# New orders on every engine, zero multiplications from the start, and the first chunk of x in one transfer

## The chip, the cores and the metric

The kernel runs on 1 core of one Trainium2 chip. The metric is the device time of the run in microseconds (us). TensorE (PE in the rows; PEld is its loading of weights), VectorE (DVE), ScalarE (ACT) and GpSimd (POOL) each work through a queue of instructions in order and wait for each other by semaphores; SyncE (SP) issues the large transfers.

## What is computed

x has 32 frames (4 clips of 8) of 128 channels and 14 x 14 pixels. Each of the two layers normalises its input in groups of 4 channels and adds its result to that input:

```python
x = x + _L0_conv_ref(_gn(x), L0_conv_W_weight)
x = x + _L1_conv_ref(_gn(x), L1_conv_weight, L1_conv_bias, L1_conv_delta, L1_conv_coded)
```

The first layer is a dynamic convolution over time: per pixel and head a softmax over 5 tap weights, and a weighted sum over the frame itself and the four before it.

```python
w_logits = jnp.einsum('tbc,oc->tbo', xt, W_weight).reshape(T, B, H, K)
weights = jax.nn.softmax(w_logits, axis=-1)
out = jnp.einsum('tbhrk,tbhk->tbhr', win, weights).reshape(T, B, c)
```

The second quantises the normalised input in steps of 2**delta and convolves it 3 x 3:

```python
q = jnp.clip(jnp.round(xg / step), -n, n - 1.0) * step
out = jax.lax.conv_general_dilated(x_q, weight, window_strides=(1, 1), padding=((1, 1), (1, 1)), ...)
```

## The kernel before

The 32 frames are 8 chunks of 4 frames; two chunks are one clip. All data stay in on-chip memory. Each engine's order is written out by hand as a list of calls at the end of its block, and semaphores tie the lists together. Every call takes the chunk as its first number.

What one chunk goes through, with the lines of the helpers:

- **First normalisation.** `statistics(0, c, pair)` on VectorE (L964), `moments` on TensorE (L291, an averaging matrix), then on VectorE `negative_mean` (L982), `negative_square` (L988), `deviation_squares` (L994) and `variance` (L1000). On GpSimd `inverse_deviation(0, b)` is a power (L780) and `shift` a product (L797). `normalise` writes g, for chunk 0 on VectorE (L1012), for the others on ScalarE (L541). Batches are chunk 0, chunk 1, and then chunks 2 and 3, 4 and 5, 6 and 7 together.
- **Tap weights.** `token_logits` on TensorE (L309); the softmax, `taps_maximum` (L1018), `shifted_logits` (L1023), `exponentials` (ScalarE, L575), `taps_sum` (L1029), `sum_reciprocal`, `probabilities`; `high_parts` (ScalarE, L582) and `low_parts` (VectorE, L1046). Logits of all chunks share one buffer, so the logits of a chunk wait for the low parts of the one before. `turn_probabilities` (TensorE, L322) and `take_rows` (ScalarE, L587) turn them.
- **Taps.** `spread_tap(c, j)` (TensorE, L340) spreads one tap's weights over the channels, into one of two buffers, so it waits for the product of the tap two before it. The frame's own tap gets the mean back on ScalarE (`own_tap`, L614). `product(c, j)` (VectorE, L1062) multiplies, and `add_tap` (GpSimd, L828) adds the products up in x1.
- **Second normalisation.** `statistics(1, c, pair)`, `moments(1, c)`, the same four steps, `inverse_deviation(1, c)`, `scale` (L788) and `shift` on GpSimd, for each chunk by itself. `scaled` (L595) and `quantise` (L605) on ScalarE write the quantised pair of frames.
- **Convolution.** 36 matmuls a chunk (L350: 2 pairs of frames, 9 positions, high and low weights). `convolve(n)` issues the next n of all 288. The first of a pair waits for its quantised pair and for the `finish` (VectorE, L1082) that empties the buffer of the chunk before. After `finish` SyncE stores the pair.

Ahead of it all, ScalarE issues four small transfers and SyncE those of x and of the convolution's weights. `step_power` and `limit_power` on GpSimd (L771, L775), `quantisation_constants` on VectorE (L1090 on), `weight_transposes` (TensorE, L275), `high_weights` (ScalarE, L570) and `low_weights` (VectorE, L1110) prepare the convolution's weights; the first spread waits for all low weights. `fixed_zeros` (GpSimd, L765) clears the padding of the parts, `selection` (VectorE, L929) makes the spreading matrix. `keep_warm(n, bank)` (L356) is n matmuls of zeros whose result nobody reads; there are 64 of them, all ahead of the first convolution.

Of the kernel before, what the change touches and what calls it, by code (L numbers as in the profile page):

```python
# [16 lines left out]
HB = 4  # L17
# [22 lines left out]
def build(nc, x, w_dyn, w_conv, bias, delta, coded, out):  # L40
# [9 lines left out]
    PAIR = 2 * PX  # L50
# [17 lines left out]
    with ExitStack() as ctx:  # L68
# [88 lines left out]
        x_in_rest = sem("x_in_rest")  # L157
# [95 lines left out]
        def _(pe):  # L253
# [138 lines left out]
            pe.wait_ge(warm_ready, 1)  # L392
            tap_weight_transpose()
# [8 lines left out]
            token_logits(0, 0, 1)  # L402
            weight_transposes(2)
            moments(0, 2)
            token_logits(0, 1, 2)
            keep_warm(1, first_bank)
            token_logits(0, 2, 4)
            keep_warm(1, first_bank)
            count_fitting()
            keep_warm(10, first_bank)  # L410
            pe.wait_ge(general_ready, 1)
            is_general = pe.value_load(general[:], min_val=0, max_val=1)
            turn_probabilities(0)
            token_logits(1, 0, 1)
            keep_warm(1, first_bank)
            token_logits(1, 1, 4)
            spread_tap(0, 0)
            keep_warm(2, conv_ps[1][:])
            spread_tap(0, 1)
            moments(0, 3)  # L420
            keep_warm(4, conv_ps[1][:])
            spread_tap(0, 2)
            keep_warm(4, conv_ps[1][:])
            turn_probabilities(1)
            token_logits(2, 0, 2)
            spread_tap(0, 3)
            token_logits(2, 2, 3)
            spread_tap(1, 0)
            keep_warm(1, conv_ps[1][:])
            token_logits(2, 3, 4)  # L430
            spread_tap(1, 1)
            keep_warm(2, conv_ps[1][:])
            spread_tap(1, 2)
            moments(0, 4)
# [906 lines left out]
```

## Time and profile before

| | us |
|---|---|
| runs of the kernel before | 108.51, 109.83, 112.15 |
| median | 109.83 |
| profiled execution, its own time | 109.71 |
| span of the profiled execution, first to last instruction | 108.0 |

| engine | busy us | share of the span |
|---|---|---|
| TensorE matmuls | 98.7 | 91% |
| VectorE | 81.7 | 76% |
| GpSimd | 61.4 | 57% |
| ScalarE | 58.4 | 54% |

A share is an average over the whole span. The span has two parts, before the first convolution and from it on, and the zero multiplications count as busy in the first. The chain that ended last goes back from the last instruction, at each step to what released it, and is 67% TensorE, 12% VectorE, 11% GpSimd.

### The profile page before, as it was taken

How to read it: one execution, taken by the hardware profiler on the slowest of the kernel's cores; microseconds unless marked ns; L12 is line 12 of the kernel's file. 1: busy time of each engine (PE TensorE's matmuls, PEld its weight loads, DVE VectorE, ACT ScalarE, POOL GpSimd, SP SyncE). 2: the span in 40 equal slices, each digit the busy share in tenths (PEclk: the TensorE clock that was granted, in tenths of full speed). 3: DMA queues.
4: the chain of work that ended last, by engine and by line, in shares of the span. 5: the costliest groups of instructions: out<-in, count | busy, mean ns of one | idle time of the engine just before them, and what ended most of it. 6: DMA issues, size and time to landing. Idle time of an engine off the chain costs nothing.

```text
span 108.0 us, 1956 instructions
## 1 busy us (share of the span) xinstructions
PE 98.7 (91%) x617; PEld 85.1 (79%) x617; DVE 81.7 (76%) x229; ACT 58.4 (54%) x153; POOL 61.4 (57%) x80
## 2 busy tenths in 40 slices
PE   0959997999999889999999999999999999999970
PEld 0243872858647359999999999999999999999960
DVE  1489799988997799986898998688649999522220
ACT  1301353897876969999882049487036228246000
POOL 6106610619999968799935969980871990040000
PEclk9999999999999999999999999999999999999999
DMA  2899920000000000002022021110220050222222
GB/s 63 219 340 373 334 82 3 0 0 0 6 0 3 0 0 9 0 0 74 6 74 74 0 80 35 39 65 13 80 74 0 0 157 1 77 81 74 74 74 74
DMA packets 8785, 7.19 MB, mean 67 GB/s; under 512 B 431, under 2 KB 8644, under 8 KB 8772
## 3 DMA queue, kind: packets, MB, share of 16 engines
q1 hardware_dynamic: 8736, 7.01, 20.8%
q8 instruction: 7, 0.11, 0.5%
q14 instruction: 6, 0.05, 0.1%
q10 hardware_dynamic: 36, 0.01, 0.0%
HBM read 3.81 MB, written 3.21 MB: 65 GB/s over the span
## 4 chain that ended last, share of the span: by engine, by line
PE 67%; DVE 12%; POOL 11%; DMA 3%; issue 2%; ACT 1%; SPq 0%; DVEq 0%; POOLq 0%; ACTq 0%
PE conv_ps L350 46%; POOL x_sb L828 10%; PE tap_ps L340 7%; DVE st L964 5%; PE front_ps L309 5%; PE tap_ps L356 4%; DMA x_sb<-in_x_dram 3%; PE turn_ps L322 2%; PE turn_ps L291 2%; POOL rstd L780 2%; DVE w_lo L1110 2%; PE conv_ps L275 1%; DVE sel L929 1%; ACT w_hi L570 1%; DVE prod L1062 1%
## 5 line engine op out<-in xcount | busy, mean ns | idle before, releaser
L350 PE MATMUL conv_ps<-q,w_lo 128*128 128x364 f32 (+1 forms) x144 | 48.5, 337 | 0.0
L350 PE MATMUL conv_ps<-q,w_hi 128*128 128x364 f32 (+1 forms) x144 | 48.2, 335 | 0.0
L828 POOL TENSOR_TENSOR x_sb<-x_sb,prod 128x784 f32<-128x784 f32 (+3 forms) x26 | 38.5, 1484 | 12.0 <-DVE x_sb L1062 7.0
L350 PEld LDWEIGHTS conv_ps<-q,w_hi 128*128 128x128 f32 x144 | 27.2, 189 | 0.2 <-issue 0.2
L350 PEld LDWEIGHTS conv_ps<-q,w_lo 128*128 128x128 f32 x144 | 27.3, 189 | 0.0
L595 ACT ACTIVATE u_int<-x_sb,sh,scl 128x196 int32<-128x196 f32 x32 | 16.4, 556 | 14.4 <-POOL sh L797 14.4
L1062 DVE TENSOR_TENSOR prod<-g_sb,tap_ps 128x784 f32<-128x784 f32 (+3 forms) x28 | 21.9, 786 | 2.8 <-PE tap_ps L340 2.0
L780 POOL TENSOR_TENSOR rstd<-ve,neg_half 128x4 f32<-128x4 f32 (+1 forms) x13 | 15.1, 1162 | 14.1 <-DVE ve L1000 14.1
L964 DVE BATCH_NORM_STATS2 st<-x_sb 128x6 f32<-128x392 f32 x32 | 17.6, 566 | 2.4 <-DMA x_sb<-in_x_dram 1.9
L1082 DVE SCALAR_TENSOR_TENSOR x_sb<-conv_ps,bias_mean,x_sb 128x196 f32<-128x196 f32 x32 | 11.9, 412 | 9.4 <-PE conv_ps L350 9.4
L340 PE MATMUL tap_ps<-rows,sel 128*128 128x392 f32 (+1 forms) x64 | 17.8, 357 | 0.4 <-DVE prod L1062 0.4
L541 ACT ACTIVATE g_sb<-x_sb,sh,rstd 128x196 f32<-128x196 f32 x28 | 14.0, 545 | 1.0 <-POOL sh L797 1.0
L309 PEld LDWEIGHTS front_ps<-wd_t,g_sb 128*98 128x98 f32 x128 | 13.4, 166 | 1.0 <-DVE parts L1046 0.7
L614 ACT ACTIVATE tap_ps<-tap_ps,std 128x196 f32<-128x196 f32 x32 | 11.4, 396 | 4.3 <-PE tap_ps L340 4.2
L309 PE MATMUL front_ps<-wd_t,g_sb 128*98 128x20 f32 x128 | 13.2, 233 | 0.2 <-DVE parts L1046 0.2
L340 PEld LDWEIGHTS tap_ps<-rows,sel 128*128 128x128 f32 x64 | 11.0, 189 | 2.4 <-DVE prod L1062 1.4
L356 PE MATMUL tap_ps<-warm 128*128 128x512 bf16 x29 | 10.6, 509 | 0.0
L356 PE MATMUL conv_ps<-warm 128*128 128x512 bf16 x35 | 9.7, 381 | 0.0
L1062 DVE TENSOR_TENSOR x_sb<-g_sb,tap_ps 128x784 f32<-128x784 f32 x8 | 7.7, 967 | 0.8 <-PE tap_ps L340 0.8
L605 ACT CAST q<-u_int 128x392 fp32r<-128x392 int32 x16 | 8.0, 511 | 0.1
L291 PEld LDWEIGHTS turn_ps<-st,avg 128*128 128x128 f32 x26 | 5.1, 213 | 3.1 <-DVE st L972 2.1
L356 PEld LDWEIGHTS tap_ps<-warm 128*128 128x128 bf16 x29 | 3.4, 127 | 4.1 <-issue 3.0
(72 smaller groups left out, 78.3 us busy)
## 6 DMA issues: line engine op xcount, KB each, us to landing
out_dram<-x_sb SPq DMA_DIRECT2D x16, 196.0 KB, 2.6
x_sb<-in_x_dram SPq DMA_DIRECT2D x7, 392.0 KB, 8.1
wc_raw<-in_L_conv_weight_dram SPq DMA_DIRECT2D x1, 576.0 KB, 7.5
x_sb<-in_x_dram SPq DMA_DIRECT2D x2, 196.0 KB, 3.1
wd_raw<-in_L_conv_W_weight_dram ACTq DMA_DIRECT2D x1, 10.0 KB
delta_row<-in_L_conv_delta_dram ACTq DMA_DIRECT2D x1, 0.0 KB
coded_row<-in_L_conv_coded_dram ACTq DMA_DIRECT2D x1, 0.0 KB
small_rows<-in_L_conv_bias_dram ACTq DMA_DIRECT2D x1, 0.5 KB
```

The lines of the kernel that those rows point to most:

```text
L309: mm = pe.matmul(logits[:, o:o + NL], tokens, wd_t[:], start=True, stop=True)
L340: mm = pe.matmul(tap_buffer(c, j)[:, 2 * q + p:2 * q + 2, 0:PX], sel[:, q, k, :], rows[c % 2][:, p:2, :], start=True, stop=True)
L350: return pe.matmul(o, weights[:, dy * KS + dx, :], q[:, pair, r0 + dy - 1:r1 + dy - 1, c0 + 2 * (dx - 1):c1 + 2 * (dx - 1)], **flags)
L356: pe.matmul(bank, warm[:, 0:P], warm[:], start=True, stop=True)
L541: act.activation(cols(g_sb, c, i, PX), cols(x_sb, c, i, PX), ACT.Identity, bias=column(sh[0], c, i), scale=column(rstd[0], c, i)).then_inc ...
L595: op = act.activation(of_pair(u_int[i // 2][:], i % 2), cols(x1_sb, c, i, PX), ACT.Identity, bias=column(sh[1], c, i), scale=column(scl, c ...
L614: op = act.activation(t, t, ACT.Identity, bias=column(std, c, i))
L780: pool.tensor_tensor(frames_of(rstd[g], g, b), frames_of(ve[g], g, b), neg_half[:, 0:HB * len(BATCHES[g][b])], ALU.pow).then_inc(rstd_read ...
L828: pool.tensor_tensor(xs, xs, prod[c % 2][j][:, f * PX:CW], ALU.add).then_inc(added, 1)
L964: op = dve.bn_stats(st[g][:, i:i + 2, :].rearrange("p i s -> p (i s)"), frames)
L1062: dve.tensor_tensor(dst[:, f:HB, :], frames, tap_buffer(c, j)[:, f:HB, 0:PX], ALU.mult).then_inc(prod_ready, 1)
L1082: op = dve.scalar_tensor_tensor(xs, of_pair(conv_ps[pair][:, 0:PAIR], i % 2), column(bias_mean, c, i), xs, ALU.add, ALU.add)
```

## The change

Nothing that is computed changes. x's first chunk comes in one transfer of 392 KB and not in two of 196 KB. On TensorE three zero multiplications stand ahead of the first transpose, the convolutions start after `spread_tap(2, 1)` and not after `spread_tap(3, 1)`, and there are 51 zero multiplications and not 64. GpSimd starts with chunk 0's power and takes the power of chunk 0's second normalisation after two of chunk 1's four additions, and that of chunks 6 and 7 after all four. VectorE and ScalarE have their lists in a new order too. The diff, cut:

```diff
@@ sync
-                if c == 0:
-                    sp.dma_start(images(cols(x_sb, 0, 0, PAIR)), x_d[:, 0:2, :]).then_inc(x_in[0], 16)
-                    sp.dma_start(images(cols(x_sb, 0, 2, PAIR)), x_d[:, 2:4, :]).then_inc(x_in_rest, 16)
-                else:
-                    sp.dma_start(images(cols(x_sb, c)), x_d[:, c * HB:(c + 1) * HB, :]).then_inc(x_in[c], 16)
+                sp.dma_start(images(cols(x_sb, c)), x_d[:, c * HB:(c + 1) * HB, :]).then_inc(x_in[c], 16)
@@ statistics
-                    dve.wait_ge(x_in_rest if c == 0 and pair else x_in[c], 16)
+                    dve.wait_ge(x_in[c], 16)
@@ tensor
             pe.wait_ge(warm_ready, 1)
+            keep_warm(3, first_bank)
             tap_weight_transpose()
             keep_warm(6, first_bank)
             moments(0, 0)
             small_transposes()
-            keep_warm(9, first_bank)
+            keep_warm(2, first_bank)
             moments(0, 1)
+            keep_warm(5, first_bank)
+            token_logits(0, 0, 4)
+            keep_warm(2, first_bank)
             weight_transposes(0)
+            moments(0, 2)
             weight_transposes(1)
+            keep_warm(7, first_bank)
+            token_logits(1, 0, 1)
+            weight_transposes(2)
+            token_logits(1, 1, 2)
+            turn_probabilities(0)
+            token_logits(1, 2, 4)
+            keep_warm(2, first_bank)
+            moments(0, 3)
             keep_warm(1, first_bank)
...
+            spread_tap(1, 4)
             keep_warm(2, conv_ps[1][:])
...
             token_logits(3, 0, 4)
-            turn_probabilities(2)
+            spread_tap(2, 0)
             keep_warm(3, conv_ps[1][:])
-            spread_tap(2, 0)
             spread_tap(2, 1)
-            keep_warm(3, conv_ps[1][:])
+            convolve(10)
             spread_tap(2, 2)
-            keep_warm(2, conv_ps[1][:])
+            convolve(3)
+            token_logits(4, 0, 1)
             turn_probabilities(3)
-            token_logits(4, 0, 1)
-            keep_warm(1, conv_ps[1][:])
-            token_logits(4, 1, 2)
+            token_logits(4, 1, 4)
+            moments(1, 1)
+            convolve(1)
             spread_tap(2, 3)
-            token_logits(4, 2, 4)
-            moments(1, 1)
+            convolve(1)
             spread_tap(3, 0)
+            convolve(5)
             spread_tap(3, 1)
-            convolve(13)
+            convolve(12)
             spread_tap(3, 2)
-            convolve(11)
+            convolve(3)
             spread_tap(3, 3)
+            convolve(1)
+            token_logits(5, 0, 3)
             moments(1, 2)
-            token_logits(5, 0, 1)
+            spread_tap(3, 4)
             convolve(2)
...
             spread_tap(5, 4)
             convolve(9)
             token_logits(7, 0, 1)
+            convolve(2)
...
+            spread_tap(7, 4)
             convolve(2)
             moments(1, 6)
-            convolve(4)
-            spread_tap(7, 3)
-            convolve(2)
-            spread_tap(7, 4)
-            convolve(42)
+            convolve(45)
             moments(1, 7)
-            convolve(69)
+            convolve(65)
@@ scalar
             squared_means(0, 1)
-            mean_and_bias(0)
-            mean_and_bias(1)
+            squared_means(0, 2)
+            exponentials(0)
             high_weights(0)
-            squared_means(0, 2)
-            high_weights(1)
             normalise(1, 0, 1)
-            high_weights(2)
-            exponentials(0)
             high_parts(0)
             normalise(1, 1, 4)
+            high_weights(1)
+            high_weights(2)
+            mean_and_bias(0)
             take_rows(0)
...
             squared_means(1, 0)
+            high_parts(2)
+            own_tap(1, 0, 4)
+            take_rows(2)
+            scaled(0, 0, 2)
+            quantise(0, 0)
...
@@ gpsimd
-            step_power()
-            limit_power()
-            fixed_zeros()
             inverse_deviation(0, 0)
             shift(0, 0)
+            step_power()
             inverse_deviation(0, 1)
             shift(0, 1)
+            fixed_zeros()
+            limit_power()
...
             add_tap(1, 1)
             add_tap(1, 2)
-            inverse_deviation(0, 4)
-            add_tap(1, 3)
-            shift(0, 4)
-            add_tap(1, 4)
             inverse_deviation(1, 0)
             scale(0)
             shift(1, 0)
+            add_tap(1, 3)
+            quantise_general(0, 0)
+            add_tap(1, 4)
+            inverse_deviation(0, 4)
+            shift(0, 4)
             add_tap(2, 0)
...
@@ vector
+            averaging_matrix()
             warm_zeros()
-            averaging_matrix()
             tap_weights()
+            selection()
             statistics(0, 0, 0)
             statistics(0, 0, 1)
             expanded_rows()
-            selection()
             squared_means(0, 0)
             statistics(0, 1, 0)
             statistics(0, 1, 1)
             negative_mean(0, 0)
+            negative_square(0, 0)
+            deviation_squares(0, 0)
+            variance(0, 0)
             statistics(0, 2, 0)
+            statistics(0, 2, 1)
+            statistics(0, 3, 0)
+            normalise(0, 0, 1)
+            negative_mean(0, 1)
+            normalise(0, 1, 3)
             small_columns()
...
```

The new order of VectorE from there to the variance of chunk 0's second normalisation, in words: softmax of chunk 0 with the statistics of chunk 4 between its steps; statistics of chunk 5; low weights; softmax of chunk 1 with the quantisation constants in it; products of chunk 0 and the statistics of chunks 6 and 7 in turn; products (1, 0) to (1, 2); softmax of chunk 2 with `statistics(1, 0, ...)` in it; the four moments of chunk 0; then products (1, 3) and (1, 4).

## Rows read from the trace of the kernel before

**Rows 1.** Busy time by stretch: PE, PEld, DVE, ACT, POOL, clock, DMA, GB/s.

```profile
11.40:42.00 30.60, 28.43 (x195) 19.85 (x194) 27.64 (x87) 22.42 (x62) 20.36 (x22) 1.00 0.10 31
42.00:104.60 62.60, 62.60 (x404) 61.98 (x402) 46.46 (x115) 34.20 (x89) 36.58 (x39) 1.00 0.16 50
```

**Rows 2.** Chain that ended last: start, length, what.

```profile
38.86 0.56 PE turn_ps L322 x4
...
42.23 2.22 PE conv_ps L350 x13
...
92.86 11.76 PE conv_ps L350 x69
...
104.64 0.42 DVE x_sb L1082
```

**Rows 3.** Timeline, ScalarE's conversion of chunk 7's first pair: start, length, instruction, idle before.

```profile
96.90 0.52 ACT L605 CAST q<-u_int 128x392 fp32r<-128x392 int32 x1
```

**Rows 4.** Timeline and DMA issues (KB, us to landing): chunk 0 of x arrives.

```profile
3.45 0.57 DVE L964 BATCH_NORM_STATS2 st<-x_sb 128x6 f32<-128x392 f32 x1 [0.47 <-DMA x_sb<-in_x_dram]
4.96 0.57 DVE L964 BATCH_NORM_STATS2 st<-x_sb 128x6 f32<-128x392 f32 x1 [0.94 <-DMA x_sb<-in_x_dram]
...
x_sb<-in_x_dram SPq DMA_DIRECT2D x7, 392.0 KB, 8.1
```

**Rows 5.** Timeline, VectorE: chunk 0 from its negative mean to its low parts.

```profile
8.08 0.14 DVE L982 TENSOR_SCALAR nm<-turn_ps 128x4 f32<-128x4 f32 x1
...
9.98 0.14 DVE L1000 SCALAR_TENSOR_TENSOR ve<-turn_ps,dev 128x4 f32<-128x4 f32 x1
...
12.55 0.95 DVE L1012 TENSOR_SCALAR g_sb<-x_sb,rstd,sh 128x196 f32<-128x196 f32 x3
...
14.27 0.37 DVE L1012 TENSOR_SCALAR g_sb<-x_sb,rstd,sh 128x196 f32<-128x196 f32 x1
...
15.69 0.32 DVE L1018 TENSOR_REDUCE mx<-front_ps 98x32 f32<-98x160 f32 x1
...
18.62 0.31 DVE L1046 TENSOR_TENSOR parts<-front_ps,parts 98x160 f32<-98x160 f32 x1
...
18.85 2.46 DVE L964 BATCH_NORM_STATS2 st<-x_sb 128x6 f32<-128x392 f32 x5
```

**Rows 6.** Timeline: first spread, products (0, 0) and (1, 2), first statistics behind them.

```profile
20.86 0.54 PE L340 MATMUL tap_ps<-rows,sel 128*128 128x196 f32 x2
...
21.81 0.76 DVE L1062 TENSOR_TENSOR prod<-g_sb,tap_ps 128x588 f32<-128x588 f32 x1
...
29.04 0.96 DVE L1062 TENSOR_TENSOR prod<-g_sb,tap_ps 128x784 f32<-128x784 f32 x1
...
29.99 0.57 DVE L964 BATCH_NORM_STATS2 st<-x_sb 128x6 f32<-128x392 f32 x1
```

**Rows 7.** Timeline: GpSimd around the power of chunk 0's second normalisation.

```profile
28.16 4.41 POOL L828 TENSOR_TENSOR x_sb<-x_sb,prod 128x196 f32<-128x196 f32 x3
...
33.42 0.16 DVE L1000 SCALAR_TENSOR_TENSOR ve<-turn_ps,dev 128x4 f32<-128x4 f32 x1
...
34.13 1.85 POOL L828 TENSOR_TENSOR x_sb<-x_sb,prod 128x784 f32<-128x784 f32 x1
...
37.93 1.01 POOL L780 TENSOR_TENSOR rstd<-ve,neg_half 128x4 f32<-128x4 f32 x1
...
39.30 0.20 POOL L797 TENSOR_TENSOR sh<-nm,scl 128x4 f32<-128x4 f32 x1
```

**Rows 8.** Timeline, TensorE: zero multiplications, and a pause ahead of the turn.

```profile
2.69 2.74 PE L356 MATMUL tap_ps<-warm 128*128 128x512 bf16 x6
...
7.59 4.02 PE L356 MATMUL tap_ps<-warm 128*128 128x512 bf16 x9
...
15.90 2.33 PE L356 MATMUL tap_ps<-warm 128*128 128x512 bf16 x10
...
18.99 0.56 PE L322 MATMUL turn_ps<-ident,parts 98*128 98x98 f32 x4 [0.75 <-DVE parts L1046]
```

More of the change, by code:

```diff
@@ new lines, in _ @@
+            spread_tap(0, 1)
+            keep_warm(6, conv_ps[1][:])
+            spread_tap(0, 2)
+            count_fitting()
+            keep_warm(2, conv_ps[1][:])
+            turn_probabilities(1)
+            spread_tap(0, 3)
+            token_logits(2, 0, 2)
+            keep_warm(1, conv_ps[1][:])
+            spread_tap(1, 0)
+            spread_tap(1, 1)
+            keep_warm(2, conv_ps[1][:])
+            moments(0, 4)
+            token_logits(2, 2, 3)
+            spread_tap(1, 2)
@@ L1154, in _ @@
-            sum_reciprocal(0)
-            deviation_squares(0, 2)
-            probabilities(0)
-            statistics(0, 5, 0)
-            variance(0, 2)
-            low_parts(0)
-            statistics(0, 5, 1)
-            statistics(0, 6, 0)
-            statistics(0, 6, 1)
-            statistics(0, 7, 0)
-            statistics(0, 7, 1)
-            taps_maximum(1)
-            shifted_logits(1)
-            product(0, 0)
+            statistics(0, 2, 1)
+            statistics(0, 3, 0)
@@ new lines, in _ @@
+            normalise(0, 0, 1)
+            negative_mean(0, 1)
+            normalise(0, 1, 3)
+            small_columns()
+            normalise(0, 3, 4)
+            negative_square(0, 1)
+            statistics(0, 3, 1)
+            deviation(0)
+            deviation_squares(0, 1)
+            taps_maximum(0)
+            variance(0, 1)
+            shifted_logits(0)
+            statistics(0, 4, 0)
+            taps_sum(0)
+            negative_mean(0, 2)
+            sum_reciprocal(0)
+            negative_square(0, 2)
@@ L1168, in _ @@
+            probabilities(0)
+            deviation_squares(0, 2)
+            statistics(0, 4, 1)
+            low_parts(0)
+            variance(0, 2)
+            statistics(0, 5, 0)
+            statistics(0, 5, 1)
+            low_weights(0)
+            low_weights(1)
+            taps_maximum(1)
+            low_weights(2)
+            shifted_logits(1)
+            quantisation_constants()
             taps_sum(1)
@@ L1171, in _ @@
             negative_square(0, 3)
-            deviation(2)
+            product(0, 0)
             deviation_squares(0, 3)
@@ L1175, in _ @@
             variance(0, 3)
+            statistics(0, 6, 0)
+            product(0, 1)
             low_parts(1)
-            product(0, 1)
             product(0, 2)
+            general_flag()
+            statistics(0, 6, 1)
             product(0, 3)
+            statistics(0, 7, 0)
+            deviation(1)
+            statistics(0, 7, 1)
             product(1, 0)
             product(1, 1)
+            product(1, 2)
+            negative_mean(0, 4)
             taps_maximum(2)
-            negative_mean(0, 4)
+            statistics(1, 0, 0)
+            negative_square(0, 4)
             shifted_logits(2)
-            negative_square(0, 4)
-            product(1, 2)
+            statistics(1, 0, 1)
             deviation_squares(0, 4)
-            statistics(1, 0, 0)
             taps_sum(2)
@@ L1191, in _ @@
             sum_reciprocal(2)
-            statistics(1, 0, 1)
             probabilities(2)
-            product(1, 3)
-            low_parts(2)
             negative_mean(1, 0)
+            deviation(2)
             negative_square(1, 0)
@@ L1199, in _ @@
             variance(1, 0)
-            deviation(3)
+            low_parts(2)
+            product(1, 3)
             product(1, 4)
@@ L1212, in _ @@
             product(2, 2)
-            product(2, 3)
-            deviation(4)
             taps_maximum(4)
@@ L1271, in _ @@
             variance(1, 4)
-            product(5, 3)
             product(5, 4)
@@ L1278, in _ @@
             sum_reciprocal(7)
+            product(6, 0)
             probabilities(7)
-            product(6, 0)
             statistics(1, 5, 0)
-            low_parts(7)
             statistics(1, 5, 1)
-            finish(3, 0)
             product(6, 1)
             product(6, 2)
+            low_parts(7)
+            finish(3, 0)
+            product(6, 3)
+            finish(3, 1)
             negative_mean(1, 5)
```

371 lines of the change are left out of this document (160 added, 211 removed).

## The prediction

> **What bounds the kernel now.** Read the busy time by stretch first. From 42.0 to 104.6 us TensorE works 62.60 of 62.60 us, VectorE only 46.46 [rows 1]. The chain that ended last says the same: from 42.23 us it is TensorE alone, convolutions with the small pieces of the next chunks between them, to 104.61, and then one VectorE step and the last store [rows 2]. So the span is three terms: 42.23 until the first convolution, 62.38 of TensorE without a pause, and 108.0 - 104.61 = 3.39 of tail. One convolution costs 11.76 / 69 = 0.170 us [rows 2].
>
> A second bound lies close behind. The last 36 convolutions need chunk 7's first quantised pair, which ScalarE finishes at 96.90 + 0.52 = 97.42 [rows 3]; TensorE comes to them at 104.61 - 36 x 0.170 = 98.49. So VectorE's and GpSimd's chain for chunk 7 had only 1.1 us to spare.
>
> Before 42 us VectorE is the fullest, 27.64 of 30.60 us [rows 1], but the timeline shows that the first convolution waits for a queue. Chunk 0's variance of the second normalisation is there at 33.42 + 0.16 = 33.58, but GpSimd takes its power only at 37.93, because two additions of chunk 1, the power of the batch of chunks 6 and 7 and that batch's shift stand ahead of it in its queue; scale and shift are out at 39.50 [rows 7].
>
> **The change: first convolution.** I follow chunk 0 through the new orders, with steps from start to start as the timeline has them (those of 0.2 to 0.8 us, one of each kind in the rows); "before" is the same event before.
>
> First transfer. Before, the halves let the first statistics start at 3.45 and the second at 4.96 [rows 4]. Afterwards both need all of chunk 0, so 4.95 or sooner. But VectorE now copies the averaging matrix, clears the zero operand, waits for the tap weights' transpose behind three zero multiplications (2.7 + 3 x 0.45 + 0.3 = 4.3) and spreads the selection (0.8), so it comes to the statistics at 5.2 anyway. Lower bound of the price: 0, hidden under that work. Upper bound: the landing of a 392 KB issue, 8.1 us in the median [rows 4], so 0.8 + 8.1 = 8.9, 3.7 us late. I take 0: the second half was in by 4.96 though issued later than the first, and the 8.1 are mostly transfers queued behind others.
>
> Moments. Chunk 0's negative mean stays at about 8.1, but its three followers come at once (0.2 each) and not between statistics: variance done at 8.95, before 9.98 + 0.14 = 10.12 [rows 5]. A power takes GpSimd 1.0 and the shift 0.3 [rows 7]: coefficients at 10.3. This power no longer stands behind the step and limit powers and the clearing of the padding; these move behind it and are needed only by the weights (about 13.4) and by the first high parts (about 15).
>
> Normalising. VectorE puts three statistics (five take 2.46, so 0.5 each) ahead, 9.0 to 10.6, then four frames (three take 0.95) and small steps: done at 12.0, before 14.64 [rows 5]. Chunk 0's largest logits at 12.85, before 15.69 [rows 5]. The softmax took 15.69 to 18.93 with two statistics and other steps between its own; afterwards it has two statistics too, so I keep 3.0: 15.85.
>
> Then the lead shrinks. TensorE turns the probabilities only behind seven zero multiplications and two logits (17.1 to 17.5). ScalarE takes the rows behind two weight conversions moved ahead of it (18.1 to 18.6), and the first spread also waits for the low weights, now behind two statistics on VectorE (18.9). First spread 19.1, before 20.86 [rows 6].
>
> Products. VectorE does shifted logits 0.25, the six quantisation constants moved here 0.7, sum and reciprocal 0.6: first product at 20.6, before 21.81 [rows 6]. Up to the end of product (1, 2) it does that product 0.7; probabilities, low parts and small steps 0.7; (0, 1) 0.9; (0, 2) and (0, 3) 0.8; four statistics moved in 2.0; three whole products 2.7 (29.04 to 29.99 with a small step in it [rows 6]); waits 0.1: 28.5, before 30.0.
>
> Statistics to quantised pair. GpSimd starts chunk 1's first addition when product (1, 1) ends, 27.6, and does two at 1.9 [rows 7]: free at 31.4. VectorE goes through largest logits 0.3, two statistics 1.0, shift, sum, reciprocal and probabilities 1.3, and the four moments 0.8: variance at 31.9. So the power runs at 31.9, and power to shift takes 39.50 - 37.93 = 1.57 [rows 7]: 33.5. ScalarE scales two frames and converts in 1.5: 35.0. TensorE is at its spread (2, 1) until 34.95, so the first convolution starts at 35.1: **7.1 us earlier**. With the full mean duration of each step, and not start to start, the same walk ends at 35.7; the late first transfer would make it 38.8.
>
> **What TensorE does later instead.** The new order convolves ten times before spread (2, 2). So spreads (2, 2) to (3, 1), the turn of chunk 3, the logits of chunk 4 and the moments (1, 1) move behind the start. Before, they took 42.23 - 38.86 - 0.23 (one zero multiplication) = 3.14 [rows 2, 8], with 0.2 more for spread (2, 2); without the pauses in that stretch 2.7. I take **3.0**. The thirteen zero multiplications fewer (51 for 64) all lie ahead of the start, where TensorE waits anyway: nothing.
>
> **Waits inside the convolving stretch.** TensorE's queue is in order, so a late spread or logit holds every convolution behind it. Going on with the walk, three places are tight. Spread (3, 4) needs product (3, 2), on VectorE at 45.6, with TensorE there at 45.8. The first convolution of chunk 1 needs the finish (0, 0), which VectorE takes behind that product: 46.4, TensorE 46.15, so 0.25 lost. Logits (7, 0) need the low parts of chunk 6: 64.0, TensorE 63.95. Bounds: 0, and 2.2 if VectorE is later by its mean durations. I take **0.4**.
>
> End: q of chunk 7 by the same walk near 94, TensorE there 0.2 later or more, so the chain of chunk 7 just does not bind.
>
> **Sum**, against the profiled execution: 108.0 - 7.1 + 3.0 + 0.4 = 104.3 span; its own time is 109.71, so 1.71 lie around the span: **106.0 us**. The median of the runs, 109.83, is 0.12 above that execution; the forecast is 0.965 of it.
>
> **Rivals.**
> *VectorE's chain sets the end.* TensorE then finishes 36 convolutions (6.13) and the tail (3.39) after chunk 7's quantised pair. For it: only 1.1 us of slack before, and VectorE's lead after product (1, 2) is 1.5, not 7. If that lead holds and no more, the pair is there at 95.9, span 105.4, time 107.1; if it is lost in waits, 97.4, 107.0, 108.7. Against it: VectorE idles 62.60 - 46.46 = 16 us of that stretch [rows 1], some of it while it waits for spreads that the new order puts earlier.
>
> *The clock falls: slower than before.* Nine zero multiplications took 4.02 us from 7.59, ten took 2.33 from 15.90 [rows 8]: 0.45 and 0.23 each, the levels of 1.2 and 2.4 GHz; before it rose TensorE had worked on without a pause from 7.59 at the latest. By my walk its longest pauses before the first convolution are 1.4 us (22.0 to 23.4, for chunk 1's low parts) and 1.1 us (29.3 to 30.4, for chunk 0's moments); the row at 18.99 has one of 0.75 behind which nothing slowed [rows 8]. If one of them drops the clock and the convolutions start at 1.2 GHz, a low stretch costs half its length. The bounds are the low stretches that the rows have: the nine multiplications, 4.02, cost 2.0 and give 108.0; all from 2.69 to 11.61, 8.9, cost 4.5 and give 110.5, slower than before. It decides from 7.4 us at the low level, where the whole gain of 3.7 is eaten. Against it: the pauses stand between zero multiplications.
>
> The Trainium skill, "TensorE: Matmul & The Clock Gate", section "HAM oscillation — how this bites in real kernels", says that pauses between bursts of matmuls can put the array back to its lower clock. Whether the new pauses are long enough for that, no row before shows; if they are, this rival's 108.0 to 110.5 is the time.
>
> *The first transfer is late.* 3.7 us later throughout: 109.7, no change.
>
> **From this to the numbers.** Likeliest, TensorE fed from 35: 0.60, 106.0, own range 104.7 to 107.4. VectorE's chain: 0.22. Clock: 0.10, half of it above 109.7. Transfer: 0.05. A stall that I did not see: 0.03. Two per cent of the median (107.6 and 112.0) is about what a measurement of this kernel tells from no change. Faster: 0.59 of the first and 0.06 of the second, 0.65; slower: 0.06; within: 0.29. The range is 104.7 to 108.7: most of the first, all of the second, and the low half of the clock.
>
> **What would show it.** First line-350 matmul near 35; GpSimd's power of chunk 0's second normalisation near 32, not behind four additions; VectorE's first statistics near 5.2; TensorE busy all of the stretch from 35 to about 101; ScalarE's conversion for chunk 7 near 94. It is wrong if the zero multiplications ahead of the convolutions are 0.43 apart, if VectorE's first statistics start after 6, if TensorE shows over 2 us of waits on VectorE behind 35, or if the last 36 convolutions start with chunk 7's pair.

## The result and the profile after

The changed kernel takes 104.10 us in the median (103.97 to 104.26 in four executions), the kernel before 109.32 on the same chip: a ratio of 0.955, 95% interval 0.947 to 0.962. The forecast was 106.0 with a lower end of 104.7: the sign is right, the gain is 0.6 us larger than the range allows. The ratios, unlike the medians, leave out executions more than 1.5% longer than the fastest of the same kernel; where those matter, the text gives them.

The profiled execution has 103.98 us with a span of 102.3. Its chain of what ended last (start, length, what) answers to [rows 2]:

```profile
30.14 0.04 issue
30.18 0.56 PE turn_ps L317 x4
...
32.44 0.66 PE conv_ps L351 x3
33.10 0.36 PE tap_ps L335 x2
33.46 1.72 PE conv_ps L345 x10
...
87.84 11.11 PE conv_ps L345 x65
98.95 0.03 issue
98.98 0.42 DVE x_sb L1082
```

The first convolution comes at 33.46, not at 42.23: 8.77 us earlier. From there to the last one TensorE takes 98.95 - 33.46 = 65.49, for 62.38 before: 3.11 more. The tail is 102.3 - 98.95 = 3.35, for 3.39. So 108.0 - 8.77 + 3.11 - 0.04 = 102.3, the whole of the change.

Busy time by stretch (columns as in [rows 1]):

```profile
11.40:33.30 21.90, 19.73 (x140) 13.51 (x138) 21.52 (x72) 16.70 (x45) 15.77 (x19) 1.00 0.11 32
33.30:98.90 65.60, 65.60 (x431) 65.23 (x430) 50.08 (x131) 41.43 (x107) 41.98 (x44) 1.00 0.15 48
```

TensorE shows no wait in the second stretch. VectorE is busy 98% of the first, and the chain runs through its queue up to 30.14; from there TensorE's own list sets the start, with the turn and logits, two pairs of spreads and three zero multiplications. The timeline (start, length, instruction, idle before and what ended it) answers to [rows 5 to 8]:

```profile
5.31 1.04 DVE L964 BATCH_NORM_STATS2 st<-x_sb 128x6 f32<-128x392 f32 x2
6.60 1.03 DVE L964 BATCH_NORM_STATS2 st<-x_sb 128x6 f32<-128x392 f32 x2
7.56 0.13 DVE L982 TENSOR_SCALAR nm<-turn_ps 128x4 f32<-128x4 f32 x1
7.69 0.82 PE L351 MATMUL tap_ps<-warm 128*128 128x512 bf16 x2
8.12 0.16 DVE L1000 SCALAR_TENSOR_TENSOR ve<-turn_ps,dev 128x4 f32<-128x4 f32 x1
8.64 1.24 PE L351 MATMUL tap_ps<-warm 128*128 128x512 bf16 x5
11.80 0.33 DVE L1018 TENSOR_REDUCE mx<-front_ps 98x32 f32<-98x160 f32 x1
14.41 0.31 DVE L1046 TENSOR_TENSOR parts<-front_ps,parts 98x160 f32<-98x160 f32 x1
17.65 0.89 PE L335 MATMUL tap_ps<-rows,sel 128*128 128x196 f32 x4
18.98 0.75 DVE L1062 TENSOR_TENSOR prod<-g_sb,tap_ps 128x588 f32<-128x588 f32 x1
21.75 0.56 PE L317 MATMUL turn_ps<-ident,parts 98*128 98x98 f32 x4 [0.86 <-DVE parts L1046]
28.71 0.36 PE L286 MATMUL turn_ps<-st,avg 128*128 128x12 f32 x2 [1.21 <-DVE ve L1000]
29.73 0.16 DVE L1000 SCALAR_TENSOR_TENSOR ve<-turn_ps,dev 128x4 f32<-128x4 f32 x1
29.97 1.01 POOL L780 TENSOR_TENSOR rstd<-ve,neg_half 128x4 f32<-128x4 f32 x1 [0.30 <-DVE ve L1000]
32.62 0.52 ACT L603 CAST q<-u_int 128x392 fp32r<-128x392 int32 x1
91.89 0.52 ACT L603 CAST q<-u_int 128x392 fp32r<-128x392 int32 x1
```

GpSimd takes chunk 0's power 0.08 us behind its variance, where 4.35 us lay between them before [rows 7]. With these two events the 8.77 us fall into three parts. The variance of chunk 0's second normalisation is there at 29.89 and not at 33.58: 3.69, from the new order of the front. The power follows 4.35 - 0.08 = 4.27 sooner: GpSimd's queue. From power to first convolution there are 33.46 - 29.97 = 3.49, for 42.23 - 37.93 = 4.30 before: 0.81. GpSimd's queue no longer ends last: the pair is quantised at 32.62 + 0.52 = 33.14, 0.3 us before TensorE comes to it.

The zero multiplications at 8.64 are 0.25 apart: TensorE is at 2.4 GHz from then on, and neither pause, 0.86 nor 1.21 us, is followed by slower matmuls. Chunk 7's first pair is quantised at 92.41; TensorE wants it 36 x 0.171 before 98.95, at 92.8.

### The profile page after: what moved, and what is told of

It is laid out like the page before. It is cut to its first block, busy times and chain, and to the rows that moved or that the text cites. A ratio compares the mean times of both kernels' runs of the same rounds, so it can differ in the third digit from the quotient of the medians.

```text
span 102.3 us, 1933 instructions
## 1 busy us (share of the span) xinstructions
PE 93.7 (92%) x604; PEld 82.8 (81%) x604; DVE 79.7 (78%) x229; ACT 59.6 (58%) x153; POOL 61.5 (60%) x80
## 4 chain that ended last, share of the span: by engine, by line
PE 70%; DVE 24%; POOL 1%; issue 1%; DVEq 0%; POOLq 0%
PE conv_ps L345 49%; PE tap_ps L335 8%; DVE st L964 8%; PE front_ps L304 8%; DVE prod L1062 3%; PE turn_ps L317 2%; DVE x_sb L1062 2%; DVE w_lo L1110 2%; PE tap_ps L351 1%; PE turn_ps L286 1%; DVE rc L1034 1%; DVE front_ps L1039 1%; DVE mx L1018 1%; DVE dif L1023 1%; DVE sel L929 1%
## 5 line engine op out<-in xcount | busy, mean ns | idle before, releaser
L964 DVE BATCH_NORM_STATS2 st<-x_sb 128x6 f32<-128x392 f32 x32 | 17.1, 564 | 0.2
L351 PE MATMUL tap_ps<-warm 128*128 128x512 bf16 x28 | 9.5, 467 | 2.8 <-DVE warm L918 2.8
L546 ACT ACTIVATE st<-st 128x4 f32<-128x4 f32 (+1 forms) x12 | 2.5, 207 | 12.7 <-DVE st L964 12.5
L286 PEld LDWEIGHTS turn_ps<-st,avg 128*128 128x128 f32 x26 | 4.4, 199 | 3.6 <-ACT st L546 3.1
L351 PEld LDWEIGHTS tap_ps<-warm 128*128 128x128 bf16 x28 | 2.9, 120 | 5.2 <-DVE warm L918 2.8
```

The source lines that it names most:

```text
L351: pe.matmul(bank, warm[:, 0:P], warm[:], start=True, stop=True)
L964: op = dve.bn_stats(st[g][:, i:i + 2, :].rearrange("p i s -> p (i s)"), frames)
```

## The experiments

**One part taken back: GpSimd's queue.** The changed kernel with this edit, one engine only:

```diff
@@ gpsimd
-            inverse_deviation(1, 0)
-            scale(0)
-            shift(1, 0)
             add_tap(1, 3)
-            quantise_general(0, 0)
             add_tap(1, 4)
             inverse_deviation(0, 4)
             shift(0, 4)
+            inverse_deviation(1, 0)
+            scale(0)
+            shift(1, 0)
+            quantise_general(0, 0)
```

> The changed kernel with one thing undone: GpSimd takes the power of chunk 0's second normalisation behind all four additions of chunk 1 and the power of chunks 6 and 7, as before. In the changed kernel that power starts at 29.97 us and the first convolution at 33.30. Theory (the queue decides): two additions of 1.9 and one power of 1.6 with a shift go ahead, 5.6 us, so the power starts near 35.6 and the first convolution near 39; of the 5.6, about 1.2 are TensorE work that stands behind the start and could not be moved, so the time rises by 4 to 5.6 us, to 108 or 109. Rival (something else holds the start, the softmax of chunk 2 or TensorE's own queue): the first convolution stays within 1 us of 33.3 and the time under 105.

Measured: 113.4 us (two of six executions at 116.8 and 117.6), ratio to before 1.039 (1.030 to 1.047). More is lost than the delay of the power was expected to cost. TensorE's timeline of this kernel:

```profile
39.98 0.69 PE L345 MATMUL conv_ps<-q,w_hi 128*128 128x392 f32 x1 [6.52 <-ACT q L603]
40.48 0.53 PE L345 MATMUL conv_ps<-q,w_lo 128*128 128x392 f32 x1
40.80 0.51 PE L345 MATMUL conv_ps<-q,w_hi 128*128 128x364 f32 x1
41.10 0.51 PE L345 MATMUL conv_ps<-q,w_lo 128*128 128x364 f32 x1
...
42.89 0.33 PE L345 MATMUL conv_ps<-q,w_lo 128*128 128x338 f32 x1
```

TensorE pauses 6.52 us, the convolutions start 6.7 later than in the changed kernel, and the first nine are some 0.30 apart and not 0.17: the granted clock of 39.9 to 42.9 is 0.51, the level of 1.2 GHz. To tell queue and clock apart, the same kernel with zeros in the pause:

```diff
             spread_tap(2, 1)
+            keep_warm(30, conv_ps[1][:])
             convolve(10)
```

> The kernel with the power of chunk 0's second normalisation behind four additions (113.39 us; TensorE pauses 6.52 us and its first convolutions from 39.98 are 0.30 apart), with thirty zero multiplications in that pause. Theory 'the queue costs the later start, 6.7 us, and the clock the rest': first convolution still near 40, now 0.17 apart from the first one on, 1.4 us less than without the filling: 110.8 to 112.0. Theory 'the queue costs all of it': 112.3 to 113.4, no change.

Measured: 110.95 (110.86 to 111.22), granted clock 1.0, first convolution at 39.99 again. The profiled convolutions end at 107.03 and 105.73, so in these two the clock was worth 1.3 us, and the queue 105.73 - 98.95 = 6.8. The profiled execution of the unfilled kernel was its fastest, 112.32; by the medians the clock was worth 2.4. Both halves of the first theory hold.

**Another part taken back: the place of the convolutions.**

```diff
             spread_tap(2, 1)
-            convolve(10)
             spread_tap(2, 2)
-            convolve(3)
...
-            convolve(1)
             spread_tap(2, 3)
-            convolve(1)
             spread_tap(3, 0)
-            convolve(5)
             spread_tap(3, 1)
-            convolve(12)
+            convolve(32)
```

> The changed kernel with one thing undone: TensorE starts to convolve only behind spread (3, 1), as before; the quantised pair is ready at 33.1 us as in the changed kernel. Twenty convolutions (3.4 us) go from ahead of that spread to behind it. Theory (TensorE's list is the second half of the gain): spread (3, 1) waits for product (2, 3) on VectorE, 38.75, so it ends near 39.2, the first convolution comes at 39.2, and the time rises by the part of the 3.4 us that fills waits now: 2.5 to 3.3 us, to 106.6 to 107.4. Rival (the work is the same and only changes places): under 1 us.

Measured: 108.97, ratio 0.999 (0.994 to 1.003). Again slower than the order alone explains. TensorE's timeline:

```profile
35.53 0.52 PE L304 MATMUL front_ps<-wd_t,g_sb 128*98 128x20 f32 x4 [1.41 <-DVE parts L1041]
...
39.75 0.53 PE L345 MATMUL conv_ps<-q,w_hi 128*128 128x392 f32 x1
```

Busy time of the same kernel by stretch; the granted clock is the number behind the five engines' times:

```profile
35.50:39.70 4.20, 4.17 (x27) 3.75 (x28) 4.15 (x13) 3.82 (x10) 3.83 (x5) 0.70 0.00 0
39.70:44.10 4.40, 4.40 (x16) 4.40 (x16) 3.14 (x7) 3.54 (x11) 4.10 (x6) 0.51 0.01 4
44.10:48.00 3.90, 3.90 (x25) 3.90 (x24) 0.40 (x1) 0.85 (x2) 0.15 (x1) 1.00 0.00 0
```

Behind a pause of only 1.41 us the clock falls, though not at once, and the first fourteen convolutions run at the level of 1.2 GHz. The same kernel with zeros in that pause:

```diff
             spread_tap(2, 2)
+            keep_warm(7, conv_ps[1][:])
             token_logits(4, 0, 1)
```

> The kernel that convolves only behind spread (3, 1) (108.97 us), with seven zero multiplications put into TensorE's pause of 1.41 us ahead of the logits of chunk 4. Theory 'that kernel lost by its order and by a fall of the clock behind the pause' (its matmuls from 35.5 to 44.1 us are at the level of 1.2 GHz): no low stretch, first convolution near 38 for 39.95, convolutions 0.17 apart from the first, 1.7 and 14 x 0.13 = 1.9 us less: 105.3 to 106.7. Theory 'order alone': 108.3 to 109.4, as without the filling.

Measured: 107.5 in the median, six of ten executions at 107.0 to 107.8, the other four at 108.7 to 112.9; the filling keeps the level in most executions, not in all. The profiled one ends its convolutions at 102.01, for 104.31 unfilled and 98.95 in the changed kernel. So in these profiles the order of the convolutions is worth 3.1 us, the clock 2.3; five executions of the unfilled kernel took less than that, 108.0 to 108.5, with a mean granted clock of 0.98. The forecast of 105.3 to 106.7 was too low because the first convolution waits for products until 39.25, not 38.

**The parts put into the kernel before.** First GpSimd's power alone:

```diff
@@ gpsimd, kernel before
+            inverse_deviation(1, 0)
+            scale(0)
+            shift(1, 0)
             inverse_deviation(0, 4)
             add_tap(1, 3)
             shift(0, 4)
             add_tap(1, 4)
-            inverse_deviation(1, 0)
-            scale(0)
-            shift(1, 0)
```

> The kernel before with one thing done alone: the power, scale and shift of chunk 0's second normalisation ahead of the other power and chunk 1's last two additions. Theory (two halves that need each other): the coefficients come near 35.3 instead of 39.5, but ScalarE scales chunk 0 behind the rows of chunk 3's neighbours and TensorE's list convolves only behind spread (3, 1), which waits for VectorE; and the last two additions of chunk 1 come 1.6 us later. So the first convolution stays within 0.7 us of 42.1 and the time within 1 us of the kernel before. Rival (the power alone is the gain): first convolution at 38, time 105 to 106.

Then with ScalarE and TensorE changed too:

```diff
@@ scalar, kernel before
             take_rows(2)
+            scaled(0, 0, 2)
+            quantise(0, 0)
             normalise(5, 3, 4)
...
-            scaled(0, 0, 1)
             take_rows(3)
-            scaled(0, 1, 3)
-            quantise(0, 0)
+            scaled(0, 2, 3)
...
@@ tensor, kernel before
             spread_tap(2, 1)
-            keep_warm(3, conv_ps[1][:])
+            convolve(10)
             spread_tap(2, 2)
-            keep_warm(2, conv_ps[1][:])
+            convolve(3)
             turn_probabilities(3)
             token_logits(4, 0, 1)
-            keep_warm(1, conv_ps[1][:])
...
             spread_tap(3, 1)
-            convolve(13)
...
```

> The kernel before with the core of the change alone: the power of chunk 0's second normalisation early as in the run before, ScalarE scales and converts the first pair directly behind the rows of chunk 2, and TensorE convolves 10 behind spread (2, 1) and 3 behind spread (2, 2); the front, the first transfer and the zero multiplications stay. Theory: coefficients at 35.3, pair at 36.9, first convolution near 37; thirteen convolutions (2.2 us) go into waits, so TensorE is 2.2 us ahead at spread (3, 1); before, chunk 7's pair had 1.1 us to spare, so between 1.1 and 2.2 us are won: 107.1 to 108.2. Then some 3 to 4 us of the whole change's 5.2 come from the front. Rival (the front gives nothing by itself): 104 to 105.

Measured: 115.2 (ratio 1.057, 1.047 to 1.066) and 113.5 (1.036, 1.027 to 1.045): both slower than before, which no theory had. Timeline of VectorE and TensorE with the power alone:

```profile
39.69 0.57 DVE L964 BATCH_NORM_STATS2 st<-x_sb 128x6 f32<-128x392 f32 x1 [2.96 <-POOL x_sb L828]
40.54 0.92 PE L322 MATMUL turn_ps<-ident,parts 98*128 98x98 f32 x4 [3.09 <-DVE parts L1046]
```

The same with all three parts:

```profile
36.52 0.44 PE L350 MATMUL conv_ps<-q,w_hi 128*128 128x392 f32 x1 [0.54 <-ACT q L603]
37.15 0.33 DVE L1027 TENSOR_REDUCE sm<-front_ps 98x32 f32<-98x160 f32 x1 [1.85 <-ACT front_ps L573]
40.29 0.57 DVE L962 BATCH_NORM_STATS2 st<-x_sb 128x6 f32<-128x392 f32 x1 [1.56 <-POOL x_sb L826]
41.14 0.56 PE L322 MATMUL turn_ps<-ident,parts 98*128 98x98 f32 x4 [1.65 <-DVE parts L1044]
47.69 0.48 PE L350 MATMUL conv_ps<-q,w_hi 128*128 128x338 f32 x1
```

In the old order VectorE has chunk 1's statistics ahead of the low parts of chunk 3. A power taken early delays chunk 1's last additions, VectorE stands 2.96 us before those statistics, TensorE 3.09 us before chunk 3's turn, and then the clock falls as well. With all three parts the first convolution comes at 36.5, for 42.1 on the timeline before. But VectorE waits 1.85 us for chunk 3's exponentials, which ScalarE now has behind its early scaling, and 1.56 for the additions; TensorE, with neither convolutions nor zeros left to issue, waits 1.65 for the turn, its granted clock from 42.5 to 49.4 is 0.51, and the convolutions end at 108.21, 3.6 us later than before. So chunk 0's early power does not pay in the old orders. That it pays with the new orders of VectorE and ScalarE, which pull chunk 1's work along, is what the changed kernel shows as a whole; no run adds or takes back those two orders by themselves.

**The second bound.** VectorE held for 1 us by two products that nobody reads, ahead of chunk 7's statistics:

```diff
...
             add_tail(1)
+            dve.tensor_tensor(hold[0][:], cols(x_sb, 7, 0, PAIR), cols(x_sb, 7, 2, PAIR), ALU.mult)
+            dve.tensor_tensor(hold[1][:], cols(x_sb, 7, 0, PAIR), cols(x_sb, 7, 2, PAIR), ALU.mult)
             statistics(1, 7, 0)
```

> The changed kernel with two VectorE products of 392 columns (about 0.5 us each, into two tiles of their own that nothing reads) ahead of chunk 7's statistics of the second normalisation. In the changed kernel chunk 7's pair is there at 92.41 us and TensorE comes to it at 92.8. But VectorE waits 1.30 us there for the moments of chunk 7, which TensorE takes only behind 45 convolutions. Theory (TensorE alone sets the end; VectorE has that wait as slack): 104.1, within 0.15. Rival (VectorE's chain sets the end): 0.6 to 1.0 us more, 104.7 to 105.1.

Measured: 104.65, with two of six executions at 108.6 and 109.0. In the profiled execution the convolutions start at 33.67 and end at 99.41, 65.74 us, 0.25 more than without the hold. Its chain shows where they go:

```profile
80.18 7.75 PE conv_ps L346 x45
87.92 0.39 PE turn_ps L287 x2
88.31 11.10 PE conv_ps L346 x65
```

The two matmuls of chunk 7's moments take 0.39 for 0.12: TensorE meets the late statistics there, in the middle of its convolutions. Chunk 7's pair is quantised 0.46 later, at 92.87, and the convolutions end 0.46 later too, so the pair keeps its 0.4 us of slack. VectorE's chain does not set the end, but less than 1 us lies between.

**What made the front earlier than forecast.** First the transfer of chunk 0 in two halves again, all else as in the changed kernel:

```diff
@@ sync
-                sp.dma_start(images(cols(x_sb, c)), x_d[:, c * HB:(c + 1) * HB, :]).then_inc(x_in[c], 16)
+                if c == 0:
+                    sp.dma_start(images(cols(x_sb, 0, 0, PAIR)), x_d[:, 0:2, :]).then_inc(x_in[0], 16)
+                    sp.dma_start(images(cols(x_sb, 0, 2, PAIR)), x_d[:, 2:4, :]).then_inc(x_in_rest, 16)
+                else:
+                    sp.dma_start(images(cols(x_sb, c)), x_d[:, c * HB:(c + 1) * HB, :]).then_inc(x_in[c], 16)
...
```

> The changed kernel with x's first chunk in two transfers of 196 KB, as before; all else as changed. In the changed kernel SyncE issues the second chunk one issue (0.5 us) sooner, and VectorE comes to chunk 1's statistics at 6.60 us and finds it there; before, it waited for it until 7.12. Theory (the single transfer is worth the early landing of chunk 1): statistics of chunk 1 at 7.1, chunk 0's negative mean 0.5 later, everything in front 0.5 later: 104.6. Rival (the extra issue does not matter, the 16 engines carry the same bytes): 104.1 within 0.1. Second rival (two halves are better, the first statistics start sooner): 103.7.

Measured: four executions from 104.2 to 105.5, two at 108.2 and 108.3. In the profiled one, of 104.16, the first statistics start at 5.30, those of chunk 1 at 6.59 and the first convolution comes at 33.46, as with one transfer. In this profile the single transfer is worth nothing. The two long executions need not come from the halves: with one transfer, and VectorE held, two of six were as long.

Then the three leading zero multiplications taken out, and in a second kernel all 51:

```diff
             pe.wait_ge(warm_ready, 1)
-            keep_warm(3, first_bank)
             tap_weight_transpose()
```

> The changed kernel without the three zero multiplications ahead of the tap weights' transpose. In the changed kernel TensorE's level rises between 7.7 and 8.6 us, before between 11.6 and 13.4. Theory (the leading zeros bring the rise forward): without them TensorE pauses ahead of the moments, the rise comes 1 to 4 us later, five zero multiplications of 0.43 instead of 0.21 and the logits of chunk 0 stand later, and the largest logits come 0.3 to 1 us later: 104.4 to 105.1. Rival (the transpose and the selection on VectorE come 1.3 us sooner and the statistics start with the transfer): 103.7 to 104.1.

> The changed kernel without any of its 51 zero multiplications. Theory of the clock: TensorE's front work has long pauses and stands at the lower level; spreads, logits and transposes take twice as long there, and the first convolutions too (0.34 us each) until the level rises: the first convolution 0.5 to 2 us later and 2 to 4 us lost behind it, 106.6 to 110. Rival (the zeros only fill waits): 103.5 to 104.1, as they are 10 us of work that nobody reads, some of it ahead of work that waits for TensorE.

Measured: without the leading three, seven executions from 103.0 to 107.3; without any, 111.6, ratio 1.030 (1.025 to 1.035). Timeline of the kernel without the three, in an execution of 107.07:

```profile
4.12 1.05 DVE L963 BATCH_NORM_STATS2 st<-x_sb 128x6 f32<-128x392 f32 x2
15.58 2.54 PE L351 MATMUL tap_ps<-warm 128*128 128x512 bf16 x6 [0.22 <-ACT g_sb L538]
36.24 0.34 PE L345 MATMUL conv_ps<-q,w_hi 128*128 128x392 f32 x1
```

And of the kernel without any:

```profile
15.19 0.85 PE L304 MATMUL front_ps<-wd_t,g_sb 128*98 128x20 f32 x4 [0.90 <-DVE parts L1029]
39.14 0.53 PE L345 MATMUL conv_ps<-q,w_hi 128*128 128x392 f32 x1
```

The leading three delay the first statistics from 4.12 to 5.31, by way of VectorE's copy of the tap weights, which waits behind them; in exchange the level rises near 8 us in the profiles of the changed kernel. Without them it can rise much later: in this profile the six zeros at 15.58 still take 0.42 each, and the first convolution is 2.9 us later than in the changed kernel (33.30 on its timeline). With no zeros at all it is 5.8 us later: four logit matmuls at 15.19 take 0.85 us, for 0.52 in the changed kernel, and the first convolutions run at the low level too. The stretch from the first convolution on is 65.5 us long in the profiles of the two halves and of the missing three, as in the changed kernel: in these two the front alone decides. The executions of 103.0 to 104.4 have no trace; that the level rose early in them is likely, not shown. Nor may the leading three secure it every time: the long executions with VectorE held, and with two halves, have the same three and a mean granted clock of 1.00; a late rise would fit them, but they have no trace.

So I freed the statistics and kept the leading three:

```diff
@@ vector
-            tap_weights()
             selection()
             statistics(0, 0, 0)
             statistics(0, 0, 1)
+            tap_weights()
@@ tensor
-            keep_warm(6, first_bank)
+            keep_warm(3, first_bank)
             moments(0, 0)
```

> The changed kernel with VectorE's selection and first two statistics ahead of its copy of the tap weights, and 3 zero multiplications for 6 ahead of the first moments; the leading three stay. Theory 'the leading zeros hold the front back by way of the copy that waits behind them' (1.2 us: first statistics at 5.31 us in the changed kernel, 4.12 without those zeros): first statistics near 4.1, moments of chunk 0 near 5.6 for 6.91, first convolution near 32.3 for 33.46, time 102.8 to 103.2. Theory 'the instant at which TensorE's level rises decides': with three zero multiplications fewer the level rises later in some or all executions, the zeros from 8 us on are 0.43 apart, first convolution at 33 to 36, time 104 to 107. Theory 'the front is bound by chunk 3's transfer': first convolution within 0.4 of 33.46, time 103.7 to 104.2.

> The changed kernel once more, beside the three others on one chip. If the level of TensorE rises near 8 us in every execution: 103.9 to 104.3 in all runs, as in its first four. If that instant wanders, as it seems to where the leading zero multiplications are missing (103.0 to 107.3): some runs up to 108, with clock 1.0 recorded and a longer span.

Measured: three executions at 103.2 to 103.6, four at 105.95 to 107.4; the changed kernel beside it 104.1 to 104.45 in five and 105.6 in one. Both theories seem to hold, the gain in the short executions and a late rise in the long ones. In the profile of the one of 105.95 the first statistics start at 4.16, the five zeros at 7.79 take 2.29, 0.46 each, and the first convolution comes at 35.07.

Last, VectorE clears the zero operand ahead of the averaging matrix, which waits for GpSimd until 2.20, and TensorE starts its zeros at 1.26 and not at 2.76. Once with the statistics first (four zeros ahead of the transpose and six behind it), once with VectorE's statistics as in the changed kernel (seven and six):

```diff
@@ vector
-            averaging_matrix()
             warm_zeros()
+            averaging_matrix()
```

> The kernel with VectorE's statistics ahead of its copy (103.2 to 107.4 us in seven executions), and VectorE's clearing of the zero operand ahead of the averaging matrix, which waits for GpSimd until 2.2 us, so that TensorE can begin its zero multiplications near 1.1 us instead of 2.76: four ahead of the tap weights' transpose, six behind it. Theory 'TensorE's level rises some time after it began to work without a pause, and the front is then bound by the statistics': the zeros from 7 us on are 0.21 to 0.25 apart in every execution, first convolution near 32.3, all executions 102.7 to 103.4. Theory 'the instant of the rise wanders whatever the zeros do': executions between 103 and 107 as before. Theory 'chunk 3's transfer bounds the front': first convolution within 0.4 of 33.46, 103.8 to 104.3.

> The changed kernel with the zero operand cleared ahead of the averaging matrix and seven leading zero multiplications for three; VectorE's statistics stay behind the copy. Theory 'the changed kernel's level already rises early enough, what its front lacks is the statistics': first convolution within 0.4 of 33.46 and 103.7 to 104.4 in all executions. Theory 'an earlier level shortens the changed kernel's front too': first convolution at 32.9 or sooner, 103.4 or less.

Measured: 103.47 (102.94 to 104.84), ratio 0.946 (0.940 to 0.951), and 104.28 (104.24 to 104.86). Timeline of the kernel with the statistics first:

```profile
7.55 1.24 PE L351 MATMUL tap_ps<-warm 128*128 128x512 bf16 x5
7.61 1.75 DVE L964 BATCH_NORM_STATS2 st<-x_sb 128x6 f32<-128x392 f32 x3 [0.53 <-DMA x_sb<-in_x_dram]
32.87 0.34 PE L345 MATMUL conv_ps<-q,w_hi 128*128 128x392 f32 x1
```

And of the one with the zeros alone:

```profile
4.42 1.47 PE L351 MATMUL tap_ps<-warm 128*128 128x512 bf16 x6
33.33 0.34 PE L345 MATMUL conv_ps<-q,w_hi 128*128 128x392 f32 x1
```

With zeros alone the level is high by 4.4 us (six take 1.47), and the first convolution is where it was: an even earlier level brings the front nothing. With both, the executions lie within 2 us instead of 4, and the median is 0.6 to 0.8 us below the changed kernel's (104.10 and 104.29), with four of six executions below all of the changed kernel's; the front then waits 0.53 us for a transfer of x. The other two took 104.6 and 104.8; in the latter the mean granted clock is 0.983, which points to a later fall, and what held the former no trace shows.

## Why the prediction was right and where it was wrong

One line of the kernel before, from VectorE's timeline, is needed here, the statistics of chunk 1:

```profile
7.12 1.05 DVE L964 BATCH_NORM_STATS2 st<-x_sb 128x6 f32<-128x392 f32 x2 [0.52 <-DMA x_sb<-in_x_dram]
```

- **Right: what bounds the kernel, and the mechanism.** The power left its queue, and TensorE is the bound from the first convolution to the end, 65.60 of 65.60 us. With the power back behind the additions 6.8 us are lost, with the convolutions back behind spread (3, 1) 3.1 us, clock apart. Together that is more than the whole gain of 5.2, so they are not shares of it: either part is worth that much only with the other orders changed too.
- **Wrong: the term "the first convolution starts at 35.1: 7.1 us earlier".** It was 8.8. The span of 102.3 is 2.0 us below the forecast 104.3: 1.7 of it is this term, and 0.4 the waits that did not come, less 0.1 elsewhere. For the variance, the power and the steps behind it the forecast had 33.58 - 31.9 = 1.7, 4.35 and 4.30 - 3.2 = 1.1; measured were 3.7, 4.3 and 0.8. GpSimd's queue was sized right. The step that failed is the walk of VectorE's queue to the variance of chunk 0's second normalisation, put at 31.9 and measured at 29.89. By the walk's own milestones, forecast and measured: negative mean 8.1 and 7.56; largest logits start 12.85 and 11.80; low parts done 15.85 and 14.72; first spread 19.1 and 17.65; first product 20.6 and 18.98; that variance 31.9 and 29.89; first convolution 35.1 and 33.46. The error grows in steps of 0.1 to 0.6. The first, 0.54, is the negative mean "at about 8.1", copied from before: there VectorE had stood 0.52 us at chunk 1's statistics until they began at 7.12 (the line above); after, they begin at 6.60 with no wait. Why that transfer was in sooner stays open: with chunk 0 in two halves again it was in by 6.59 too. Another 0.5 came up to the largest logits, 0.1 up to the low parts, 0.3 from there to the first spread, 0.6 from there to the variance: steps taken a little too long, none of them tested by itself. Behind the variance 0.4 were given back.
- **Not the cause: the level as such.** From the last frame of g to the largest logits the forecast has 0.85 us, and 0.71 were measured at the level of 2.4 GHz; at 1.2 GHz, in the profile without the leading three, it was 2.1. So the forecast had the high level there already. A rise still earlier than near 8 us moved nothing; a late one would have put the start at 35 to 36, where the forecast had it.
- **Right: "nothing" for the first transfer.** VectorE came to the statistics at 5.31 (forecast 5.2), and with the transfer split they and the first convolution came at the same time.
- **Right in size: what TensorE does later, 3.0.** It was 3.11. **Wrong: waits inside the stretch, 0.4.** No wait of TensorE shows in it.
- **The rival "VectorE's chain sets the end"** did not happen, but was near: 0.4 us of slack at chunk 7's pair, and holding VectorE for 1 us cost 0.25, at chunk 7's moments.
- **The rival "the clock falls"** did not happen in the four executions of the result. It did in four other kernels, behind pauses of 1.41, 1.65, 3.09 and 6.52 us, and in the two of them that were also run with the pause filled it was worth some 1 to 2.5 us. The changed kernel is not free of it: in the execution of 105.6 its mean granted clock is 0.984. The rival's mechanism was right. Its chance of 0.10 hung on two pauses, forecast at 1.4 and 1.1 and measured at 0.86 and 1.21; the first as forecast would have been as long as the 1.41 that brought a fall, so that it came out shorter is luck. The Trainium skill, "TensorE: Matmul & The Clock Gate", section "HAM oscillation — how this bites in real kernels", says that pauses between bursts return the array to its lower clock; the runs with filled and unfilled pauses agree.

## What to carry to other kernels

Work that is pulled ahead in one engine's queue pays only if what stood beside it there is not what another engine's queue waits for next: the early power alone made the old kernel 5.7% slower, by a wait and the clock fall behind it. When a forecast walks a new order, waits must be worked out anew at each step and not copied with the old starting times; here that is most of the first 0.5 us. And where a kernel's bound is TensorE, look at the pauses just ahead of its long stretch and at what the engine does in its first microseconds: the pauses set the clock at which the stretch begins, the first microseconds how soon it can begin.

## What was not expected of the hardware

The granted clock in the records says 1.00 for the first microseconds even where the zeros are 0.43 apart; only later falls show (0.51). The first rise has to be read from the spacing of equal matmuls. Its instant seems to differ between executions of one program: they took 103.0 to 107.3 us without the leading zeros, though only one of them has a trace. The Trainium skill, "TensorE: Matmul & The Clock Gate", section "Part 1: The HAM clock gate (the "warmup" mystery)", says that the number of slow matmuls at the start varies from run to run; the times of the seven executions fit that. And a fall can come late: behind the pause of 1.41 us twelve logit matmuls still ran at full speed (1.20 us, 1.14 in the changed kernel), and the moments behind them, at 37.31, took 0.57 for 0.37; the granted clock is 0.98 from 35.5 to 37.3 and 0.50 from there to 39.7.
